# An attention and feed-forward kernel: earlier sine table, and other waits, shares and queues in the last half of the batch

## The diff under test

The sine table's load moves from the end of ScalarE's loads to SyncE's queue, ahead of the stripes. In the last half of the last sequence TensorE turns each tile as its own norm is done. In `means` the addition of epsilon comes ahead of the sign change of the mean, and the power waits only for the former. VectorE's norms of the last output use the mean and the power, without the product of the two; in the last half VectorE makes three tiles and ScalarE one, and ScalarE stores its tile through its own queue.

```diff
--- before.py
+++ after.py
@@ -166,6 +166,7 @@
         s_low_out = sem("s_low_out")
         s_rowT, s_rowT_act, s_rowT_dve = sem("s_rowT"), sem("s_rowT_act"), sem("s_rowT_dve")
         s_y_act, s_y_dve, s_y_pool = sem("s_y_act"), sem("s_y_dve"), sem("s_y_pool")
+        s_x1_end = sem("s_x1_end")
         s_ln2_end = sems("s_ln2_end", NG)
 
         s_xT_lo, s_rot_add, s_hid_lo, s_ln1, s_ln2 = (
@@ -215,6 +216,7 @@
 
             sp.dma_start(xa[0][:, 0:TG, :], tokens_of(0)[:, 0:TG, :]).then_inc(s_x0_in[0], 16)
             sp.dma_start(w_raw[:, D:2 * D], wk[0]).then_inc(s_wk_in, 16)
+            sp.dma_start(sin_sb[:, :, :], sin_t).then_inc(s_table_in, 16)
             for n in range(NB):
                 sp.dma_start(*stripe(1, n)).then_inc(s_xq_in, 16)
             sp.dma_start(wv_sb, wv[0]).then_inc(s_wvo_in, 16)
@@ -272,9 +274,10 @@
                 sp.dma_start(out[c].rearrange("(n p) d -> p n d", p=P), x1[c % RING][:, :, :]).then_inc(s_stored[c % RING], 16)
 
             def store_half(h, c):
-                sp.wait_ge(s_y_act, h + 1)
+                if h == 0:
+                    sp.wait_ge(s_y_act, h + 1)
                 sp.wait_ge(s_y_dve, h + 1)
-                ts = slice(TG * h, TG * (h + 1))
+                ts = slice(TG * h + h, TG * (h + 1))
                 sp.dma_start(out[c].rearrange("(n p) d -> p n d", p=P)[:, ts, :], x1[c % RING][:, ts, :]
                              ).then_inc(s_stored[c % RING], 16)
 
@@ -323,7 +326,7 @@
             store_half(0, B - 1)
             store_half(1, B - 1)
             for i in range(RING):
-                sp.wait_ge(s_stored[i], 16 * (len(range(i, B, RING)) + (LAST % RING == i)))
+                sp.wait_ge(s_stored[i], 16 * (len(range(i, B, RING)) + 2 * (LAST % RING == i)))
 
         @block.gpsimd
         def _(pool):
@@ -409,13 +412,13 @@
             def first_rstd(h, c):
 
                 ts = slice(TG * h, TG * (h + 1))
-                pool.wait_ge(s_ln1[h], LN1_STEPS * c + 3)
+                pool.wait_ge(s_ln1[h], LN1_STEPS * c + 2)
                 pool.tensor_tensor(ln1[:, 7, ts], ln1[:, 5, ts], minus_half[:, ts], ALU.pow).then_inc(s_ln1[h], 1)
 
             def second_rstd(h, c):
 
                 ts = slice(TG * h, TG * (h + 1))
-                pool.wait_ge(s_ln2_end[h], 3)
+                pool.wait_ge(s_ln2_end[h], 2)
                 pool.tensor_tensor(ln2[:, 7, ts], ln2[:, 5, ts], minus_half[:, ts], ALU.pow).then_inc(s_ln2_end[h], 1)
                 pool.wait_ge(s_ln2_end[h], 4)
                 pool.tensor_tensor(ln2[:, 6, ts], ln2[:, 4, ts], ln2[:, 7, ts], ALU.mult).then_inc(s_ln2_end[h], 1)
@@ -734,9 +737,14 @@
                 ins.then_inc(s_attn[h], 1)
 
             def turn_x1(h, c):
-                pe.wait_ge(s_x1[h], c + 1)
+                if c < LAST or h == 0:
+                    pe.wait_ge(s_x1[h], c + 1)
                 dst = next_bank("x1T", h, c)
                 for t in range(TG):
+                    if c == LAST and h == 1 and t < TG - 1:
+                        pe.wait_ge(s_x1_end, t + 1)
+                    elif c == LAST and h == 1:
+                        pe.wait_ge(s_x1[h], c + 1)
                     ins = pe.transpose(dst[:, t * P:(t + 1) * P], x1[c % RING][:, TG * h + t, :], ident[:, :])
                 ins.then_inc(s_x1T[h], 1)
 
@@ -1090,7 +1098,6 @@
             act.dma_start(w_raw[:, 0:D], wq[0]).then_inc(s_wq_in, 16)
             act.dma_start(xa[0][:, TG:NT, :], tokens_of(0)[:, TG:NT, :]).then_inc(s_x0_in[1], 16)
             act.dma_start(cos_sb[:, :, :], cos_t).then_inc(s_table_in, 16)
-            act.dma_start(sin_sb[:, :, :], sin_t).then_inc(s_table_in, 16)
 
             def exponentials(r, c):
                 act.wait_ge(s_max[r], c + 1)
@@ -1202,10 +1209,15 @@
                     act.wait_ge(s_ln2, LN2_STEPS * (c + 1))
                 ins = act.activation(x1[c % RING][:, t, :], x1[c % RING][:, t, :], ACT.Identity, bias=ln2[:, 6, t:t + 1],
                                      scale=ln2[:, 7, t:t + 1])
-                if c == LAST and t % TG == 1:
+                if c == LAST and t in (1, TG):
                     ins.then_inc(s_y_act, 1)
                 elif c < LAST and t == (TG - 1 if c in SHARED else NT - 1):
                     ins.then_inc(s_y, 1)
+
+            def store_quarter(c):
+                act.wait_ge(s_y_act, 2)
+                act.dma_start(out[c].rearrange("(n p) d -> p n d", p=P)[:, TG, :], x1[c % RING][:, TG, :]
+                              ).then_inc(s_stored[c % RING], 16)
 
             def row_copy(r, c):
 
@@ -1517,7 +1529,7 @@
             second_norm(0, B - 1)
             second_norm(1, B - 1)
             second_norm(4, B - 1)
-            second_norm(5, B - 1)
+            store_quarter(B - 1)
 
         @block.vector
         def _(dve):
@@ -1594,6 +1606,8 @@
                                         ALU.subtract, ALU.mult)
                 if t % TG == TG - 1:
                     ins.then_inc(s_x1[t // TG], 1)
+                elif c == LAST and t > TG - 1:
+                    ins.then_inc(s_x1_end, 1)
 
             def row_copy(r, c):
 
@@ -1623,8 +1637,8 @@
                     ins = dve.bn_aggr(ln[:, 2:4, t], stat[:, t, :])
                 ins.then_inc(done, 1)
                 dve.wait_ge(done, before + 1)
+                dve.tensor_scalar(ln[:, 5, ts], ln[:, 3, ts], LN_EPS, None, ALU.add).then_inc(done, 1)
                 dve.tensor_scalar(ln[:, 4, ts], ln[:, 2, ts], -1.0, None, ALU.mult).then_inc(done, 1)
-                dve.tensor_scalar(ln[:, 5, ts], ln[:, 3, ts], LN_EPS, None, ALU.add).then_inc(done, 1)
 
             def first_means(h, c):
                 dve.wait_ge(s_stat1[h], c + 1)
@@ -1642,10 +1656,10 @@
                 means(stat2, ln2, h, s_ln2_end[h], 0)
 
             def second_norm(t, c):
-                if t % TG == 2:
-                    dve.wait_ge(s_ln2_end[t // TG], 5)
-                ins = dve.tensor_scalar(x1[c % RING][:, t, :], x1[c % RING][:, t, :], ln2[:, 7, t:t + 1], ln2[:, 6, t:t + 1],
-                                        ALU.mult, ALU.add)
+                if t in (2, TG + 1):
+                    dve.wait_ge(s_ln2_end[t // TG], 4)
+                ins = dve.tensor_scalar(x1[c % RING][:, t, :], x1[c % RING][:, t, :], ln2[:, 2, t:t + 1], ln2[:, 7, t:t + 1],
+                                        ALU.subtract, ALU.mult)
                 if t % TG == 3:
                     ins.then_inc(s_y_dve, 1)
 
@@ -2140,6 +2154,7 @@
             second_means(1, B - 1)
             second_norm(2, B - 1)
             second_norm(3, B - 1)
+            second_norm(5, B - 1)
             second_norm(6, B - 1)
             second_norm(7, B - 1)
 
```

## The program it belongs to

```python
x = L0_attn_x                                    # (8, 1024, 128), float32
x = _layernorm(x + _L0_attn_ref(x, wq, wk, wv, wo), axis=-1)
x = _layernorm(x + _L0_ffn_ref(x, w1, b1, w2, b2), axis=-1)

def _layernorm(x, axis=-1, eps=1e-05):
    m = jnp.mean(x, axis=axis, keepdims=True)
    v = jnp.var(x, axis=axis, keepdims=True)
    return (x - m) / jnp.sqrt(v + eps)
# attention: q, k rotated with cos and sin tables, then softmax(q k^T) v, times wo
# feed-forward: gelu(x bw1^T + b1) bw2^T + b2, bw = mean|w| * sign(w)
```

## Where the time went without the edit

| what | value |
|---|---|
| median of three runs (lowest, highest) | 274.72 us (274.64, 275.26) |
| profiled execution: its time | 274.9 us |
| profiled execution: its span | 273.1 us |
| granted TensorE clock, mean | 0.99 |
| busy PE, PEld | 260.4 us (95%), 209.3 us (77%) |
| busy DVE, ACT, POOL | 221.3 us (81%), 219.1 us (80%), 194.0 us (71%) |
| chain that ended last, by engine | PE 68%, POOL 11%, DVE 8%, issue 5%, ACT 3%, DMA 2% |
| median time to landing, sine table's load (256 KB, first 20 us) | 6.6 us |
| the same, cosine table's load (256 KB) | 5.3 us |
| the same, a stripe (128 KB) | 5.1 us |

### Its profile

How to read it: one execution, slowest core, us unless ns; L and a number is a source line. 1 busy time by engine, 2 the same in 40 slices (tenths; PEclk the granted TensorE clock), 3 DMA queues, 4 the chain that set the end, 5 groups by cost and what they waited for, 6 DMA issues and landing times.

```text
span 273.1 us, 5111 instructions
## 1 busy us (share of the span) xinstructions
PE 260.4 (95%) x1487; PEld 209.3 (77%) x1487; DVE 221.3 (81%) x590; ACT 219.1 (80%) x390; POOL 194.0 (71%) x328
## 2 busy tenths in 40 slices
PE   8899999999999999999999999999999999999870
PEld 3688989987789587859889688859885888897640
DVE  3798999999889887899868977798686838746993
ACT  3379965465899778999998998979788798687872
POOL 3033134771939947999899774999999779896772
PEclk9999999999999999999999999999999999999995
DMA  7944949587998698936574588329980730002123
GB/s 180 207 89 152 179 117 171 112 188 213 214 168 179 131 238 190 170 73 200 128 176 107 202 205 191 88 89 240 208 226 2 227 102 0 4 2 77 48 67 117
DMA packets 57627, 38.74 MB, mean 142 GB/s; under 512 B 32000, under 2 KB 52992, under 8 KB 57600
## 3 DMA queue, kind: packets, MB, share of 16 engines
q1 hardware_dynamic: 56640, 37.57, 58.7%
q10 hardware_dynamic: 960, 0.85, 1.3%
HBM read 15.99 MB, written 11.01 MB: 99 GB/s over the span
## 4 chain that ended last, share of the span: by engine, by line
PE 68%; POOL 11%; DVE 8%; issue 5%; ACT 3%; DMA 2%; ACTq 1%; POOLq 0%
PE pair L690 18%; PE bank L707 16%; POOL hid_lo L435 6%; PE bank L775 5%; PE bank L733 4%; PE pair L751 3%; PE pair L752 3%; PE bank L783 3%; PE bank L784 3%; DMA sin_sb<-in_sin_dram 2%; PE bank L721 2%; PE pair L764 2%; PE pair L766 2%; PE pair L765 2%; PE bank L740 2%
## 5 line engine op out<-in xcount | busy, mean ns | idle before, releaser
L435 POOL TENSOR_TENSOR hid_lo<-hid,hid_hi 128x1024 fp32r<-128x1024 f32 x28 | 65.9, 2382 | 2.4 <-ACT hid_hi L1176 2.2
L1105 ACT ACTIVATE prob<-pair,negmax 128x128 f32<-128x128 f32 (+3 forms) x64 | 47.2, 741 | 15.5 <-DVE negmax L1550 11.7
L707 PE MATMUL bank<-probT,xa 128*128 128x512 f32 (+3 forms) x160 | 53.5, 482 | 0.0
L1550 DVE CUSTOM_DVE_ANT_0 pair<-pair,mask_row 128x128 f32<-128x128 f32 (+3 forms) x64 | 48.0, 766 | 6.7 <-PE pair L690 6.0
L707 PEld LDWEIGHTS bank<-probT,xa 128*128 128x128 f32 x160 | 29.4, 190 | 22.7 <-issue 17.9
L1561 DVE STREAM_TRANSPOSE turned<-prob 128x128 f32<-128x128 f32 (+7 forms) x56 | 38.9, 723 | 3.9 <-ACT prob L1105 3.5
L372 POOL TENSOR_TENSOR xT_lo<-xT,xT_hi 128x512 fp32r<-128x512 f32 x14 | 18.1, 1294 | 29.2 <-ACT xT_hi L1135 29.1
L690 PE MATMUL pair<-qkT_hi 128*128 128x512 f32 (+3 forms) x96 | 35.1, 366 | 0.2 <-ACT tok L1142 0.2
L1169 ACT ACTIVATE hid<-pair,b_sb,alpha 128x1024 f32<-128x1024 f32 x28 | 32.7, 1205 | 0.3 <-PE pair L752 0.2
L690 PE MATMUL pair<-qkT_hi,qkT_lo 128*128 128x512 f32 (+3 forms) x96 | 32.8, 341 | 0.0
L690 PE MATMUL pair<-qkT_lo,qkT_hi 128*128 128x512 f32 (+3 forms) x96 | 32.7, 341 | 0.0
(11 more groups left out here) (119 smaller groups left out, 642.2 us busy)
## 6 DMA issues: line engine op xcount, KB each, us to landing
probT<-turned SPq DMA_DIRECT2D x96, 116.0 KB, 2.3
low_squares<-turned SPq DMA_DIRECT2D x8, 832.0 KB, 3.7
probT<-low_squares SPq DMA_DIRECT2D x32, 208.0 KB, 4.2
xq<-in_L_attn_x_dram SPq DMA_DIRECT2D x28, 128.0 KB, 4.0
xa<-in_L_attn_x_dram SPq DMA_DIRECT2D x7, 512.0 KB, 5.0
out_dram<-x SPq DMA_DIRECT2D x7, 512.0 KB, 3.6
hid<-in_L_ffn_w_dram SPq DMA_DIRECT2D x2, 256.0 KB, 3.4
out_dram<-x SPq DMA_DIRECT2D x2, 256.0 KB, 2.3
```

What stands on the lines that cost most here:

```text
L435: pool.tensor_tensor(hid_lo[:, j, :], hid[:, j, :], hid_hi[:, j, :].bitcast(F32), ALU.subtract).then_inc(s_hid_lo[j], 1)
L707: ins = pe.matmul(bank_of["px", g, c][:, 0:n * P], xa[c % 2][:, j, :], probT[g][:, :, TG * j:TG * j + n, :].rearrange("p n m i -> p m n i" ...
L1105: act.activation(prob[r % 3][:, 0:(r + 1) * P], pair_of["score", r, c][:, slice(*columns(r))], ACT.Exp, scale=-1.0, bias=negmax[:, r:r + 1 ...
L1550: dve.tensor_tensor_reduce(mine, mine, mask_row[:, T - (r + 1) * P:T], -1.0, -MASKED, ALU.add, ALU.min, negmax[:, r:r + 1]).then_inc(s_max ...
```

## On the chip

New time over old: 0.9973, so close to no change.

| what | before | after |
|---|---|---|
| median of 16 runs (lowest, highest) | 274.98 us (274.62, 275.47) | 274.40 us (273.60, 274.80) |
| ratio after to before, 95% interval | | 0.9973 (0.9966 to 0.998) |
| profiled execution: time, span | 274.9 us, 273.1 us | 274.42 us, 272.6 us |
| first rotation starts (profiled) | 8.97 us | 8.84 us |
| `yT` of the last half starts (profiled) | 264.14 us | 264.02 us |

The kernel is faster by 0.27%: 0.0027 x 274.98 = 0.74 us, with an interval of 0.55 to 0.93. The profiled pair is 0.48 us apart.

A forecast was written before the change was run, and what follows sets the result against it. TensorE was taken as busy nearly throughout, waiting only at both ends, where the change acts. Gains of 0.45 (sine table), 0.25 (turning) and 0.35 (end) sum to 1.05, so 273.65 us; predicted 273.6, range 273.0 to 274.3.

The forecast's parts named there:

- the bound that got 0.70: Whole kernel: faster by over 0.3%, chance 0.70; within 0.3% had 0.26, slower by over 0.3% had 0.04.
- The table's wait of 1.61 us, of which 0.65 us is to be had: Start: VectorE idles 1.61 us for the sine table before its first rotation; issuing it earlier gives up to 0.65 us.
- the next bound: Start: the twelve projection matmuls the rotation also needs are done at 8.30 us, the last starting at 8.02.
- the 0.45 I counted: Start: gain counted for the earlier sine table, out of up to 0.65 us, as later stripes and weights may cost some.
- The stripes and the weights behind them start about 0.45 us later and may take a part back.: Start: loads issued behind the moved sine table begin about 0.45 us later and may reduce its gain.
- What I trusted least: That the early gain survives 250 us of mostly TensorE work; if it does not, 274.1 us.
- 0.25 us for turning tile by tile: Last stretch: TensorE freed about 0.45 us earlier; VectorE gains its 0.26 us wait for the turned result, counted 0.25.
- 0.35 us at the end: Very end: skipped norm multiplication, output tiles split three to VectorE and one to ScalarE, and earlier power together give 0.35 us.
- the skipped product and the share of three tiles: Last norms: skip a 0.20 us multiplication; VectorE makes three tiles in 0.90 us, ending near 269.95 instead of 270.30.
- The power's earlier start: Very end: the power no longer waits for the second small VectorE operation, about 0.08 us.
- the ends of the two stores might collide: End: with first heads delayed by later stripes and weights, strongest opposite case, 275.3 us; slower by over 0.3%: 0.04.

## Afterwards

### Why the direction was right, the sum too large, and two of its steps wrong

The forecast was 273.6 us in a range of 273.0 to 274.3, which is 1.05 less than 274.7, and faster by over 0.3% with a chance of 0.70. Measured were 0.74 us less (0.27%, interval 0.20% to 0.34%): faster, in the stated direction, but 0.3 us less than the sum, and just short of the bound that got 0.70. The median of 274.40 lies 0.1 us above the range. The range was set from 274.72 for the kernel before, which over 16 runs took 274.98; the measured ratio on 274.72 gives 273.98, inside it.

The main cause of the gain is that two stretches of waiting off TensorE's dense work became shorter: the first rotation no longer waits for the sine table (with the table alone moved the kernel took 274.57 us where before took 275.10), and the last output is normed 0.29 us sooner after its input is ready (with the table put back and all else kept, 274.75). What is missing from the sum is mainly the 0.25 us counted for the turning tile by tile, which gave nothing.

- **The table's wait of 1.61 us, of which 0.65 us is to be had.** Right as a mechanism: the rotation is now released by a projection matmul. The step that failed is the next bound: I took it that the projection matmuls are done with the one that starts at 8.02 us, and held TensorE's pace in one execution for a property of the kernel. In that one TensorE had its full rate before 4.7 us; in the profiled one after the change not until about 6.1, its first four transposes took twice as long, and the matmuls were through 0.43 us later. The rotation moved by 0.13 us in that pair, and by 0.41 where only the table was moved. Over many runs the table is worth 0.53 to 0.58 us (interval 0.30 to 0.88). That the 0.45 I counted lies within it is luck: I had taken it off the 0.65 for the later stripes, and these cost nothing.
- **"The stripes and the weights behind them start about 0.45 us later and may take a part back."** They don't. The stripes start 0.48 us later and land 4.1 us after issue in the median, where it was 5.1. In the executions with the first fillers in place, the difference of the rotation's start to before (0.50 later with the table put back; 0.41 earlier with it alone moved, 0.13 earlier in the kernel after, and 0.13 earlier with the turning put back) was found again at 264 us as 0.48 later, and 0.38, 0.12 and 0.19 earlier. All but the second of these hold 0.08 that the last half's first power gained, so the early shift itself arrived as 0.56, 0.38, 0.04 and 0.11. What I trusted least, that an early gain survives 250 us of mostly TensorE work, held within about 0.1 us there. It did not hold as closely for the largest shift: without the first fillers 0.97 later than after became 1.26.
- **0.25 us for turning tile by tile.** This is the term that failed outright. The step of the forecast was that VectorE waits 0.26 us for the turned result and would get this back. There was no such wait. The piece of 0.26 us named "issue" in the chain runs from the moment the result was there (256.27) to the start of VectorE's second addition (256.54), and in it VectorE was still at the first; its two additions follow each other by 0.60 us, as its other operations of this size do, and it is busy for 6.90 of 6.90 us around them. After the change the same piece is 0.27. TensorE was freed 0.45 us earlier, as forecast (0.32 by the turning itself), but nothing on the path used it, and its second turning of results then waited 0.33 us for a bank that VectorE frees. From the power to `yT` it is 13.43 us before, 13.44 after, and 13.42 with the turning put back to one wait for all four tiles.
- **0.35 us at the end.** Nearly right: 6.16 us from `yT` to the last norm became 5.87, so 0.29, and the same 5.87 with the table put back. Of its parts the skipped product and the share of three tiles held (0.86 us for three on VectorE, where I said 0.90). The power's earlier start did not: it began 0.06 us sooner and took 1.10 instead of 1.03 us. The same reordering brought 0.08 us at the first power of the last half, where I had counted nothing. That the ends of the two stores might collide didn't come true: the span ends 2.7 us after the last norm, where it was 2.8.

Sum by what was measured: 0.53 to 0.58 for the table, 0 for the turning, 0.29 + 0.08 for the last half, 0.90 to 0.95; the whole kernel's 0.74 with its interval up to 0.93 is a little under that, and more runs would be needed to say whether the parts overlap.

### What to carry to other kernels

When a wait for a load is taken away at the start of a kernel, what stands behind it can be the chain through TensorE at its starting rate. Here that rate rose at 4.6 us in one execution and 6.1 in another, and the times of one kernel lay 1.2 us apart with it; look at how fast the first matmuls follow each other in each profile before one of them is taken as the next bound. Before a piece of the chain is counted as a wait, look at the timeline of its engine: here a piece named "issue" lay under an operation of the same engine, and nothing was to be had. Before an engine is freed earlier, ask what it will wait for next: here it was a bank freed by the engine that was to profit. Where parts of a change are too small for the times, compare the distance of two fixed operations in each trace (here power to `yT`, and `yT` to the last norm); from the power to `yT` it was 13.42 to 13.44 us in six kernels, however their starts differed.

### What the runs showed of the hardware

- TensorE started every execution at its lower rate and rose at a different moment: at 4.57 us and at 6.13 us after the start in two kernels with the same eight fillers from 1.17 us on. The page TensorE: Matmul & The Clock Gate of the Trainium skill, section What's actually happening, states that the point of transition depends on where in the hardware's free-running measurement the first matmul lands, and that it varies by ±0.5 us. The traces agree that it varies, but by more, 1.6 us between these two: the fillers of 512 columns follow each other by 0.43 us up to that point and by 0.22 behind it, and the transposes by 0.22 us or 0.12 us.
- The PEclk row reads 1.00 over the first microseconds, where eight fillers of 512 columns took 3.60 us in all and four later ones 0.86 us. The clock record has its first entry at the rise. The mean granted clock tells of the fall at the end (0.50), not of the low rate at the start; in all six profiled executions the fall came 262.8 us after the rise.
- Without the first eight fillers the kernel takes 1.24 us more (ratio to before 1.0018, where with them it is 0.9973), though they compute nothing.
- The small power on GpSimd (128x4) took 1.03 us where VectorE's norms of the output had begun 0.17 us before it, in both kernels with the old order of VectorE's two small operations ahead of it, and 1.10 where they had begun 0.10 us before it, in each of the four kernels with the changed order. Beside VectorE's `yT`, which reads a bank, it took 1.01 us in all six, though that operation had begun the same 0.17 or 0.10 us before it. So the lead alone isn't the cause, and the cause isn't shown. The page SBUF — State Buffer of the Trainium skill, section SBUF: two separate sides, states that VectorE, for some kinds of its operations, and GpSimd take turns at a shared pair of ports, for a whole instruction each; an added 0.07 us is less than one norm of 0.30 us, and no run here tells whether that is what is seen.
